# Squares for the second norm on ScalarE, another order of the drain, more filler matmuls, and a later statistic

**Trace summary.** The page is one execution under the profiler, slowest core; times in us unless marked ns, Lnnn a source line. Parts: engine busy times, 40 slices in busy tenths (PEclk is TensorE's granted clock), DMA queues, the critical chain, the costliest instruction groups (busy, mean ns, idle before and its releaser), DMA issues. The chain is left out here.

```text
span 416.3 us, 8115 instructions
## 1 busy us (share of the span) xinstructions
PE 374.6 (90%) x2060; PEld 250.5 (60%) x2060; DVE 314.5 (76%) x905; ACT 186.6 (45%) x480; POOL 262.0 (63%) x354
## 2 busy tenths in 40 slices
PE   8989997889989999899799977779998998999886
PEld 4434542544736638456274635658887887888454
DVE  5788899989999999999999754326665665666637
ACT  3453345436553555335243440225554554555360
POOL 1243454748858948679488777515886886688621
PEclk9999989989999999999999999699999999999999
DMA  8475736542433434444330113121332233232196
GB/s 241 113 164 136 251 111 174 154 100 69 122 89 97 110 82 110 100 109 103 82 84 26 47 40 93 32 59 47 92 95 76 81 101 90 67 91 69 45 393 208
DMA packets 35886, 45.33 MB, mean 109 GB/s; under 512 B 5370, under 2 KB 22658, under 8 KB 35698
## 3 DMA queue, kind: packets, MB, share of 16 engines
q1 hardware_dynamic: 31522, 35.92, 32.4%
q0 software_dynamic: 4320, 8.89, 6.5%
HBM read 17.03 MB, written 12.03 MB: 70 GB/s over the span
## 5 line engine op out<-in xcount | busy, mean ns | idle before, releaser
L1280 POOL TENSOR_TENSOR qS<-S,qT 128x512 f32<-128x512 f32 x56 | 71.3, 1274 | 50.5 <-DVE S L1602 27.6
L1471 POOL DMA_INDIRECT y_dram<-S x71 | 70.7, 996 | 18.1 <-issue 16.3
L1302 POOL DMA_INDIRECT h_dram<-h,target_i x56 | 56.4, 1007 | 15.2 <-issue 15.2
L1845 DVE COPY qS<-ff 128x256 f32<-128x256 f32 x71 | 30.2, 425 | 41.3 <-PE ff L932 41.3
L607 PE MATMUL ff<-hT,watt 128*128 128x512 f32 x76 | 42.5, 645 | 3.1 <-ACT decay L1013 2.2
L1589 DVE TENSOR_TENSOR at<-vs,obank 128x512 f32<-128x512 f32 x64 | 43.6, 683 | 0.3
L1237 ACT ACTIVATE S<-ff 128x256 f32<-128x256 f32 x71 | 27.3, 384 | 35.1 <-PE ff L925 34.7
L1602 DVE TENSOR_TENSOR_SCAN S<-decay,S,at 128x512 f32<-128x512 f32 x32 | 40.8, 1274 | 0.6
L1602 DVE TENSOR_TENSOR_SCAN S<-decay,at 128x512 f32<-128x512 f32 x32 | 38.8, 1214 | 0.7
L923 PE MATMUL ff<-w_hi,vs 128*128 x71 | 34.1, 481 | 4.7 <-issue 3.2
L1095 ACT ACTIVATE work<-ff 128x512 f32<-128x512 f32 x32 | 19.0, 594 | 41.1 <-PE ff L752 41.1
(11 more groups left out here) (254 smaller groups left out, 817.9 us busy)
## 6 DMA issues: line engine op xcount, KB each, us to landing
vs<-vT SPq DMA_DIRECT2D x64, 256.0 KB, 3.0
S<-h_dram SPq DMA_DIRECT2D x71, 64.5 KB, 1.8
xall<-in_x SPq DMA_DIRECT2D x8, 256.0 KB, 5.6
work<-in_w13T SPq DMA_DIRECT2D x8, 256.0 KB, 3.1
w_hi<-y_dram SPq DMA_DIRECT2D x4, 512.0 KB, 4.9
w_lo<-y_dram SPq DMA_DIRECT2D x4, 512.0 KB, 8.1
out<-xall SPq DMA_DIRECT2D x7, 256.0 KB, 2.7
w_sb<-in_w2T SPq DMA_DIRECT2D x1, 1280.0 KB, 6.9
```

The source lines that it names most:

```text
L1280: pool.tensor_tensor(qS[:, v, :], S[:, v, :], qT[:, b % 2, :], ALU.mult).then_inc(s_qS, 1)
L1302: pool.indirect_dma_start(out=h_dram[:, :], out_offset=bass.IndirectOffsetOnAxis(ap=target_i[:, b % 2, k, t:t + 1], axis=0), in_=token_row ...
L1471: pool.indirect_dma_start(out=y_dram[:, :], out_offset=bass.IndirectOffsetOnAxis(ap=rows[:, u, P:P + 1].bitcast(I32), axis=0), in_=y_sb[:, ...
L1845: dve.tensor_copy(t_GT[:, u % RING, :], ff[2 + u % 2][:, 0:HID]).then_inc(s_tGT, 1)
```

**Starting point.**

| | before |
|---|---|
| median of three runs | 420.96 us |
| the profiled execution | 418.44 us |
| its span | 416.3 us |
| PE busy | 374.6 us (90%) |
| DVE busy | 314.5 us (76%) |
| ACT busy | 186.6 us (45%) |
| POOL busy | 262.0 us (63%) |

**Reference program.**

```python
h = layernorm(x) * (1 + ca) + sa
x = x + ga * attention(h)              # gated linear attention, a recurrence over N = 1024 tokens
h = layernorm(x) * (1 + cb) + sb       # the second norm: mean and variance of each row of x
x = x + gb * ffn(h)

def layernorm(x, eps=1e-05):
    m = mean(x); v = var(x)            # over the 128 columns of a row
    return (x - m) / sqrt(v + eps)

def ffn(x):                            # 2 shared experts, and the top 2 of 8 routed ones
    shared = sum of silu(x @ sw1.T) * (x @ sw3.T) @ sw2.T
    rw, sel = top_k(x @ router_w.T + expert_bias, 2); rw = softmax(rw)
    return shared + sum over the two of rw * expert(x)
```

**Modification.** On VectorE, the residual of a block now also accumulates its row sums (`accum_out=sum2`). For all blocks but the last, ScalarE squares the rows with the negated mean as bias and accumulates (`square_x2`), and `variance_2` uses that sum, where VectorE had computed `bn_stats` and `bn_aggr`; the last block keeps `statistics_2`, as its lines are in `drain`. In `period`, VectorE's calls change with it, as the diff shows. GpSimd's `negate_mean` reads `sum2` and stands one period earlier, later in it. In the drain, GpSimd's `weights(b)` moves ahead of the last scatter of block b, `add_shared(a)` behind all scatters of block c; ScalarE takes `silu_chunk(c, 0)` ahead of `weigh(c)` and `take_shared(b)` later; TensorE takes `up(b, 2)` ahead of `transpose_x2(c, 0)`. TensorE gets one filler in each of periods 1 and 2, and one of two fillers of period 2 moves behind `transpose_x2`. The raw statistics of the fifth block move to the end of the first period.

```diff
@@ -204,6 +204,9 @@
         minus = sb("minus", [P, NT])
+        sum2 = sb("sum2", [P, NT])
+        square2 = sb("square2", [P, NT])
+        spare2 = sb("spare2", [P, NT, P])
         nmr2 = sb("nmr2", [P, NT])
@@ -310,6 +313,7 @@
         s_nmean2 = sem("s_nmean2")
+        s_square2 = sem("s_square2")
         s_xn2 = sem("s_xn2")
@@ -819,14 +823,18 @@
                 on(up, i - 3, 3)
+                if i < 3:
+                    keep_busy(ff[1], 1)
                 on(means, i - 1, i + 1, i - 2)
...
                     project(i + 1, 3)
-                    keep_busy(ff[1], 2)
+                    keep_busy(ff[1], 1)
                 on(transpose_x2, i - 2, i)
+                if i == 2:
+                    keep_busy(ff[1], 1)
                 if i != 2:
@@ -878,8 +886,8 @@
                 up(b, 1)
+                up(b, 2)
                 transpose_x2(c, 0)
-                up(b, 2)
                 logits(c)
@@ -1064,6 +1072,14 @@
                 ins.then_inc(s_xn2, 1)
+
+            def square_x2(b):
+                wait(act, s_nmean2, b + 1)
+                wait(act, s_var2, b)
+                for t in range(NT):
+                    ins = act.activation(spare2[:, t, :], xall[:, b * NT + t, :], ACT.Square, bias=nmean2[:, t:t + 1],
+                                         accum_out=square2[:, t:t + 1])
+                ins.then_inc(s_square2, 1)
 
@@ -1173,6 +1189,7 @@
                 on(finish_decay, i + 1)
+                on(square_x2, i - 1)
                 on(silu_chunk, i - 2, 1)
@@ -1187,6 +1204,7 @@
                 take_shared(z)
+                square_x2(b)
                 silu_chunk(a, 0)
@@ -1209,13 +1227,13 @@
                 silu_chunk(b, 3)
+                silu_chunk(c, 0)
                 weigh(c)
-                silu_chunk(c, 0)
                 take_shared(a)
                 silu_chunk(c, 1)
-                take_shared(b)
                 silu_chunk(c, 2)
                 silu_chunk(c, 3)
+                take_shared(b)
                 take_shared(c)
@@ -1332,9 +1350,10 @@
             def negate_mean(b):
 
-                wait(pool, s_st, 2 * b + 2)
+                wait(pool, s_x2, b + 1)
                 wait(pool, s_st2, b)
-                pool.tensor_tensor(nmean2[:, :], mv2[:, :, 0], minus[:, :], ALU.mult).then_inc(s_nmean2, 1)
+                wait(pool, s_square2, b)
+                pool.tensor_tensor(nmean2[:, :], sum2[:, :], minus[:, :], ALU.mult).then_inc(s_nmean2, 1)
 
@@ -1343,7 +1362,7 @@
 
-            pool.memset(minus[:, :], -1.0)
+            pool.memset(minus[:, :], -1.0 / P)
             pool.memset(gather_v[:, :, :], 0.0).then_inc(s_gather, 1)
@@ -1378,7 +1397,6 @@
                 on(scatter, i - 3, 0, 2)
-                on(negate_mean, i - 2)
                 on(query, i, 1)
@@ -1400,6 +1418,7 @@
                 on(score_gap, i - 2)
+                on(negate_mean, i - 1)
                 if i == 2:
@@ -1413,19 +1432,19 @@
                 scatter(z, 0, 2)
-                negate_mean(a)
                 query(c, 1)
...
                 query(c, 3)
-                scatter(z, 4, 7)
+                scatter(z, 4, 6)
+                negate_mean(b)
+                scatter(z, 6, 7)
                 query(c, 4)
...
                 query(c, 5)
-                negate_mean(b)
                 query(c, 6)
@@ -1442,14 +1461,14 @@
                 offset_2(c, NB + 4)
-                scatter(b, 2, 8)
+                scatter(b, 2, 7)
+                weights(b)
                 add_shared(z)
+                scatter(b, 7, 8)
                 score_gap(c)
                 number_rows(c)
-                scatter(c, 0, 6)
-                weights(b)
+                scatter(c, 0, 8)
                 add_shared(a)
-                scatter(c, 6, 8)
                 weights(c)
@@ -1651,18 +1670,19 @@
             def residual(b):
                 wait(dve, s_out, b + 1)
+                wait(dve, s_nmean2, b)
                 bank = at[0] if b == NB - 1 else bbank
...
                     xt = xall[:, b * NT + t, :]
-                    ins = dve.scalar_tensor_tensor(xt, o, orstd[:, t:t + 1], xt, ALU.mult, ALU.add)
+                    ins = dve.scalar_tensor_tensor(xt, o, orstd[:, t:t + 1], xt, ALU.mult, ALU.add,
+                                                   accum_out=sum2[:, t:t + 1])
                 ins.then_inc(s_x2, 1)
...
             def statistics_2(b):
                 dve.wait_ge(s_x2, b + 1)
-                wait(dve, s_st2, b)
                 dve.memset(carrier[:, 0:1], 0.0)
-                link = Chain(dve, s_st, 2 * b)
+                link = Chain(dve, s_st, 0)
                 for t in range(NT):
@@ -1673,8 +1693,13 @@
             def variance_2(b):
 
-                wait(dve, s_st, 2 * b + 2)
-                dve.tensor_scalar(squares(b)[0][:, NT * H + NT:NSQ], mv2[:, :, 1], 1e-5, None, ALU.add).then_inc(s_var2, 1)
+                if b < NB - 1:
+                    wait(dve, s_square2, b + 1)
+                    ins = dve.tensor_scalar(squares(b)[0][:, NT * H + NT:NSQ], square2[:, :], 1.0 / P, 1e-5, ALU.mult, ALU.add)
+                else:
+                    wait(dve, s_st, 2)
+                    ins = dve.tensor_scalar(squares(b)[0][:, NT * H + NT:NSQ], mv2[:, :, 1], 1e-5, None, ALU.add)
+                ins.then_inc(s_var2, 1)
 
@@ -1717,8 +1742,6 @@
             widen_norms(0)
-            dve.wait_ge(ld["xrest"], LD["xrest"])
-            raw_statistics(4 * NT, 5 * NT)
             normalise_k(0)
@@ -1742,6 +1765,8 @@
                 update(0, 7)
+                dve.wait_ge(ld["xrest"], LD["xrest"])
+                raw_statistics(4 * NT, 5 * NT)
                 normalise_k(1)
@@ -1777,7 +1802,6 @@
                 on(update, i, 6)
-                on(statistics_2, i - 1)
                 on(product, i - 2, 0)
```

**Predicted.** VectorE and TensorE, nearly full, were taken to bound the periods, and TensorE's work that the experts wait for the drain's end. 421.0 - 3.5 (periods) - 6 (drain) = 411.5 us, range 407 to 418.

**Outcome.** The edit saved 2.8% of the run time.

The change takes the kernel from 420.75 us to 406.90 us (medians of four runs each; 405.54 to 408.33 after). The ratio is 0.972, 95% interval 0.968 to 0.976: faster. A later set of runs of the same kernel gave 0.962 (0.956 to 0.969). That ratio leaves out executions in which the clock was lower; with all six the median is 407.68 us against 418.73, which is 0.974.

A forecast was written before the change was run, and what follows sets the result against it.

The forecast's parts named there:

- the larger term: In the drain: moving `weights(b)` some 10 us earlier removes TensorE's wait and the half clock behind it, 6 us.
- The wait in the drain: TensorE's idle 4.9 us behind ScalarE and GpSimd, plus 2.2 us of half clock, go away; about 1 us returns, so 6 us.
- The earlier scatters: In the drain: the last scatter comes some 2.5 us earlier, without the shared sum ahead, so rows are there in time.
- VectorE's relief: In the periods: VectorE gains about 0.8 us per block, 5.6 us in seven, of which 3.5 us counted.
- The fillers: In the periods, on TensorE: two more fillers take some of VectorE's gain; no size of their own.
- ScalarE's squares: In the periods: ScalarE has room for the squares and idles before the SiLU that follows them; no cost counted.
- the strongest rival: Squares wait for GpSimd's mean, holding VectorE's variance 1 us each period; costs 7 us, ends at 418.5 us; no separate chance.

**Why the prediction was right, and where a term was off.**

The forecast was 411.5 us, with 407 to 418, from 421.0: 6 us in the drain and 3.5 in the periods. The measured medians are 420.75 and 406.90 us, 13.9 less, a tenth of a microsecond outside the range; the ratio of 0.972 is 11.7 us less. Both are more than the 9.5 us of the forecast: the drain gave somewhat more than 6 us, and the fillers, which were to take, gave. The main cause of the outcome is the one that the forecast named for the larger term: in the drain ScalarE stood at the weighing of the last block until GpSimd had got through six scatters to `weights(b)`, and TensorE stood behind ScalarE. With that one call moved the drain took 6.7 us less.

**The wait in the drain.** The forecast took TensorE's idle 4.9 us and the half clock behind it, 2.2 us, and gave 1 us back to waits behind. The drain went from 41.74 to 34.98 us in the trace, 6.8 us. With only this one call of GpSimd moved, it took 35.05 us and the kernel 412.0 us against 418.7 (ratio 0.985), and the whole new drain alone 411.1 (0.986). The traces with `weights(b)` ahead of the last block's scatters differ only ahead of `down(b)`: the drain took 34.2 us in the three where the clock stayed full there, 35.0 and 35.1 in the two with one stretch of half clock, and 36.2 in one where more of it was at half clock. So at full clock it gave 7.5 us, and nothing was given back: the 1.47 us in which TensorE waits for the last product ahead of `down(c)` stood there before the change too. The half clock is the second part of it: the granted clock was 0.61 on average in the six microseconds after the hole, most of them at the lower of its two levels (1.2 and 2.4 GHz), and the same 32 matmuls took 6.02 us instead of 3.57. The Trainium skill says of this in "TensorE: Matmul & The Clock Gate", part 1, that "the default state is throttled, and activity releases the throttle"; the traces here agree, as the clock was low when TensorE took up its work after 4.9 idle us, and stayed at 1.00 in the same place once the hole was gone.

**The earlier scatters.** The forecast had the last scatter 2.5 us earlier, only so that the rows would be there in time. Counted from the last residual it ended 1.6 us earlier in the first trace of the whole change (27.6 us behind it instead of 29.3), and 2.4 us earlier in the three traces of the new order where the clock stayed full at the start of the drain (26.8 or 26.9 us), as was forecast. With `weights(b)` alone moved it ended 0.6 us earlier, and the drain took 35.05 us; it was the stretch of half clock, and not the scatters, that set it apart from the shortest, 34.19. So this is a margin, and no cause of the gain.

**VectorE's relief.** The forecast had 1.24 us less for each block's statistics, 0.4 back for the accumulation, 0.8 net, of which TensorE, nearly as full, would take part: 3.5 us over seven blocks. The net relief is 1.12 us, as VectorE's busy time in a full period went from 24.93 to 23.81 us. The accumulation costs it nearly nothing, where 0.4 us had been counted: the four instructions of a residual take 348 ns each instead of 345 and start 0.27 us apart instead of 0.26, and the reads of the accumulator, 84 ns each, lie beside them. The Trainium skill, "VectorE: DVE Perf Modes", section "Two Vector instructions with no wait between them", says that an operation with an accumulator output is two instructions; the trace agrees, with 24 reads for 24 residual instructions, and shows that the second is nearly hidden here. Half of the relief did come through: full periods are 26.0 us instead of 26.6 in every trace with the squares on ScalarE, 0.56 us each. The other half became waits of VectorE for a SiLU (7.8 us of idle before the products instead of 3.5), as TensorE's matmuls and the SiLU behind them now end last. The mechanism was right. The size of the term, 3.5 us, is not settled by the times: the squares alone gave 1.9 us, with 4 us to nothing in the interval, and taking them out of the whole change cost 1.8 us by the medians and 6 by the ratios. The traces have periods 4.5 us shorter with the squares alone and 3.7 us shorter with them than without them in the otherwise changed kernel. The 3.0 us between the first two traces hold the fillers and stretches of half clock too, so that they come near 3.5 is in part chance.

**The fillers.** This is the step that failed. The forecast put "two more fillers" among the things that take some of the gain. They give. In every one of five traces without them the clock was at half in a stretch between 72 and 92 us, and in none of three with them. With the fillers, and VectorE's work unchanged, the third and fourth period together went from 51.9 to 50.7 us, 1.2 us less. With the squares on ScalarE these two periods took 52.6 and 51.1 us in the two traces without the fillers, and 50.1 and 49.9 with them, so 1.0 to 2.8 us less. The times point the same way, but at the edge of the noise: without the fillers the otherwise whole change took 409.3 us, a ratio of 0.980 (0.974 to 0.986), where the whole change has 0.972 (0.968 to 0.976) and 0.962 (0.956 to 0.969) in other sets of runs.

**ScalarE's squares.** The forecast said that they fit in ScalarE's idle time, and named as the strongest rival that VectorE would wait for them 1 us in each period. VectorE waited for them once in seven blocks, 1.1 us in the first trace of the whole change and 0.9 us in the second. ScalarE's squares cost it about 1.5 us in a period (13.94 to 15.42 us busy), in the time that it had waited for TensorE.

**The fifth block's statistics.** The forecast gave the later place of these statistics no term, and none is seen: VectorE's first `normalise_k` starts at 21.11 us instead of 21.44, and the 0.87 us of statistics and the wait behind them gave way to a wait of 1.44 us for TensorE. No run moves them alone.

**What the traces do not carry.** The two spans differ by 9.8 us, the medians by 13.9. The profiled execution of before, 418.44 us, was faster than all four that make its median, and that of after, 408.33 us, the slowest of its four. In eight traces the first `normalise_k` starts between 18.4 and 21.4 us and the stretch behind the experts takes 26.4 to 28.6 us, without order by kernel, and stretches of half clock come and go. An estimate term by term from the traces, about 7 us of drain, 3.5 us of squares and 1 to 3 of fillers, comes to 11.5 to 13.5 us. The times fit it: drain and fillers without the squares have a ratio of 0.977 and the squares alone 0.995, together 0.973. One price of the change is left open: in the last period the clock fell to half at 215.6 and 214.5 us in the two traces of the whole change, and at 204.7 and 218.3 without the fillers, but not before 227.8 us with the squares alone, nor before 230.5 us in any trace with the statistics on VectorE. It shows only where the squares, the new drain and the later statistics come together. TensorE's idle times ahead of it (0.53, 1.44 and 0.87 us) are the same in before and after, and no run isolates it.

**What to carry to other kernels.**

When an engine has a hole of some microseconds between two stages, follow the chain through it to the call that came last and ask what that call was waiting for: here two instructions of GpSimd, 0.36 us together, behind six scatters of 1.3 us each, which they did not depend on. Moving them cost nothing that the runs show and gave 6.7 us, of which 2.45 us were the half clock behind the hole. Where two engines are both nearly full, as here at over 93%, count on a part of what relieves one of them: here half came through in a full period. And price fillers in the short gaps of TensorE by the stretches of half clock that they take away, and not by their own length alone.

**What the runs showed of the hardware.**

- The accumulator output is all but free on VectorE in a run of four 128x128 instructions: starts are 0.27 us apart with it and 0.26 without. On ScalarE it costs little as well. The 28 squares took 10.8 us and their accumulator reads 5.3 us, 189 ns each, but nearly all of a read lies beside a square: together they hold the engine for 11.5 us. The squares, with a bias for each row, start 385 ns apart, which is the distance of the 128x128 activations that have a bias and a scale for each row and no accumulator. Those with a scale alone start 292 ns apart; no run tells whether the bias or the accumulator makes the difference.

```profile
L1080 ACT ACTIVATE spare<-xall,nmean 128x128 f32<-128x128 f32 x28 | 10.8, 390 | 1.3 <-POOL nmean L1356 1.3
L1080 ACT ACTIVATION_READ_ACCUMULATOR spare<-xall,nmean 128x1 f32 x28 | 5.3, 189 | 0.0
```

- Fillers of about 0.9 us each went along with a granted clock of 1.00 instead of 0.76 for 84 to 88 us, though TensorE was busy for most of the four microseconds ahead either way: 2.86 us before the change, 3.17 after. Without the fillers in the otherwise changed kernel it was busy for 3.13 us there, and the clock fell all the same. The filler that moved behind `transpose_x2` filled the 0.87 us in which TensorE had waited there for ScalarE. No run tells the moved filler from the added ones.
- The time of one kernel varied by 2% with the clock: the whole change took 401.87 us at a mean granted clock of 0.998, and 408.4 at 0.977. The clock is not all of it, as two executions between them took 404.35 us at 0.985 and 406.95 at 0.992.
